# Rearranging the handover from block 2 to attention, the first new wq split, and the order of the output products

**Trace summary.** One profiled execution on the slowest core, in us unless ns is written; L12 is line 12 of the kernel. 1 busy time (PEld: TensorE's weight loads), 2 busy tenths in 40 slices (PEclk: granted clock), 3 DMA queues, 4 the chain that ended last, 5 costly groups with the idle time before them and its releaser, 6 DMA issues.

```text
span 1337.5 us, 23874 instructions
## 1 busy us (share of the span) xinstructions
PE 1314.1 (98%) x7240; PEld 1139.0 (85%) x7240; DVE 997.6 (75%) x2232; ACT 773.5 (58%) x1561; POOL 913.3 (68%) x1097
## 2 busy tenths in 40 slices
PE   8999999989999999999999999999999999999998
PEld 6788877878888888888888888888888888888886
DVE  4644431868888888888788888888888888887876
ACT  4744310366665666666666666666666666655564
POOL 0333143478897778777877887788778777877762
PEclk9999999989999999999999999999999999999999
DMA  8666575335666555656565555556555655555545
GB/s 197 221 235 214 196 266 184 75 120 172 157 163 183 144 159 157 199 146 166 151 185 159 152 166 175 167 154 174 165 162 152 183 150 165 155 143 144 143 158 189
DMA packets 266216, 225.62 MB, mean 169 GB/s; under 512 B 149254, under 2 KB 226183, under 8 KB 262919
## 3 DMA queue, kind: packets, MB, share of 16 engines
q1 hardware_dynamic: 262024, 190.91, 49.9%
q0 software_dynamic: 4096, 33.56, 7.3%
HBM read 185.07 MB, written 72.89 MB: 193 GB/s over the span
## 4 chain that ended last, share of the span: by engine, by line
PE 89%; DVE 5%; issue 2%; POOL 1%; ACT 1%; DMA 1%; SPq 0%; DVEq 0%; POOLq 0%; ACTq 0%
PE ps L1308 26%; PE ps L1310 26%; PE ps L1309 26%; PE ps L1585 6%; PE ps L1495 2%; POOL prob L688 1%; PE ps L1330 1%; DVE w_lo L962 1%; PE ps L1501 1%; DVE prob L1234 0%; DVE prob_turned L1192 0%; PE ps L1408 0%; DMA xT<-in_xT 0%; PE ps L1407 0%; DVE wq_lo L962 0%
## 5 line engine op out<-in xcount | busy, mean ns | idle before, releaser
L1234 DVE CUSTOM_DVE_ANT_0 prob<-ps,row_mask,neg_scale 128x640 f32<-128x640 f32 x256 | 223.8, 883 | 57.2 <-PE ps L1310 51.3
L909 ACT ACTIVATE prob<-prob,neg_max 128x640 f32<-128x640 f32 x256 | 213.0, 832 | 76.4 <-DVE neg_max L1234 76.0
L688 POOL TENSOR_SCALAR prob<-prob,row_inv 128x640 f32<-128x640 f32 x256 | 202.6, 805 | 43.0 <-DVE row_inv L1242 39.5
L655 POOL TENSOR_TENSOR pT_lo<-pT_lo,pT_hi 128x1024 fp32r<-128x1024 f32 x63 | 152.3, 2417 | 77.2 <-ACT pT_hi L709 77.2
L592 POOL DMA_DIRECT2D kv_rows<-in_kv x128 | 62.7, 490 | 150.2 <-issue 107.9
L1308 PE MATMUL ps<-kT_hi,qT_hi 128*128 128x320 f32 x512 | 159.4, 311 | 2.8 <-DVE kT_lo L962 2.1
L1310 PE MATMUL ps<-kT_hi,qT_lo 128*128 128x320 f32 x512 | 158.8, 310 | 0.0
L1309 PE MATMUL ps<-kT_lo,qT_hi 128*128 128x320 f32 x512 | 158.8, 310 | 0.0
L1308 PE MATMUL ps<-pT_hi,v_hi 128*128 128x512 f32 x320 | 131.4, 411 | 0.0
L709 ACT ACTIVATE qT_hi<-ps 128x512 fp32r<-128x512 f32 x64 | 38.4, 601 | 158.5 <-PE ps L1495 158.5
L1310 PE MATMUL ps<-pT_hi,v_lo 128*128 128x512 f32 x320 | 126.3, 395 | 0.0
(11 more groups left out here) (248 smaller groups left out, 3775.6 us busy)
## 6 DMA issues: line engine op xcount, KB each, us to landing
kv_rows<-in_kv POOLq DMA_DIRECT2D x128, 256.0 KB, 4.6
prob_rows<-prob_turned SPq DMA_DIRECT2D x63, 512.0 KB, 2.6
pT_lo<-prob_rows SPq DMA_DIRECT2D x252, 128.0 KB, 2.8
k_in<-kv_rows SPq DMA_DIRECT2D x256, 64.0 KB, 3.2
v_in<-kv_rows SPq DMA_DIRECT2D x64, 256.0 KB, 3.6
wq_in<-in_wq SPq DMA_DIRECT2D x32, 384.0 KB, 4.3
row_mask<-mask_rows SPq DMA_DIRECT2D x64, 160.0 KB, 3.7
w_in<-in_w SPq DMA_DIRECT2D x9, 1024.0 KB, 5.9
```

What stands on the lines that cost most here:

```text
L655: gp.tensor_tensor(late(pTl), f32(late(pTl)), f32(late(pTh)), ALU.subtract).then_inc(s_ll, 1)
L688: gp.tensor_scalar(prob[:, h, :], prob[:, h, :], row_inv[:, h:h + 1], 1.0, ALU.mult, ALU.mult).then_inc(s_pn, 1)
L909: act.activation(prob[:, h, :], prob[:, h, :], ACT.Exp, bias=neg_max[:, h:h + 1], scale=-1.0, accum_out=row_sum[:, h:h + 1]).then_inc(s_e, 1)
L1234: dve.tensor_tensor_reduce(out=prob[:, h, :].rearrange("p (k n) -> p k n", k=2), in0=ps[:, bank:bank + 2, 0:KHALF], in1=row_mask[u][:].rea ...
```

**Old kernel.**

- median of 3 runs (lowest to highest): 1337.74 us (1335.81 to 1337.76)
- profiled execution / its span: 1339.2 us / 1337.5 us
- busy: TensorE, VectorE, ScalarE, GpSimd: 98%, 75%, 58%, 68%
- 250 to 260, 260 to 270 us: TensorE busy, granted clock: 9.90 us, 1.00; 10.00 us, 1.00
- 270 to 280 us: 7.53 us, 0.91
- 280 to 290 us: 8.58 us, 0.92
- 290 to 300 us: 8.88 us, 0.83
- 340 to 600 us: 257.02 us, 1.00
- 600 to 900 us: 300.00 us, 1.00
- late products of a steady step: 531.53 to 532.93 us
- TensorE's waits in the first step: second xs, lo / probabilities, three / oT_lo: 0.66 / 1.18 / 0.71 us

**Task.**

```python
x = x + lora_mlp(x, W_gate, W_up, W_down, A_*, B_*, lora_indices)       # block 1: silu(gate) * up, down, F = 1376
x = x + moe_lora(x, language_ids, W, Wr, A, B)                          # block 2: base + 2 * top-2 gated LoRA, 8 experts
x = x + paged_attention(x, Wq, Wk, Wv, Wo, norms, caches, table, lens)  # block 3: see below
x = x + einsum('bij,bkj->bik', x, weight[adapter_ids])                  # block 4

def paged_attention(x, ...):
    q, k, v = x @ Wq.T, x @ Wk.T, x @ Wv.T          # 32 / 8 / 8 heads of 128
    q, k = rope(rmsnorm(q, q_norm_w), pos), rope(rmsnorm(k, k_norm_w), pos)
    k_all, v_all = concat(k_cache[block_table], k), concat(v_cache[block_table], v)
    probs = softmax(where(valid, q @ k_all.T * D ** -0.5, -1e30))
    return (probs @ v_all) @ Wo.T
```

**Patch.**

- VectorE reduces the first angle before the gates and the second one between the gates and the gated products; it splits the first wq before it adds the first half of block 2, ropes the first query before it adds the second half, and turns the first keys and ropes the first key after that.
- ScalarE copies the hi part of the first wq between the gates' exponential and their transposes, and the hi parts of wo and of the second xs before the first projection; the copies of the first query, the first keys and the new key are placed among the eight seeds.
- GpSimd makes the lo parts of the second xs and of wo before the first rotation. The second xs and the first rope terms have buffers of their own.
- TensorE projects row 0 ahead of the last chunk of block 2, and turns the query ahead of the transposes of x.
- In the last row of group 0, VectorE splits chunks 2 and 3 of the next wq after the fourth masking, and TensorE projects keys and values with them after the late products.
- The products with oT_hi all come before those with oT_lo, and only those wait for it. The lo part of b_up is made after the first of its two hi copies.

```diff
...
         x2 = [pair(f"x2_{c}", hi, lo, [P, T])
-              for c, (hi, lo) in enumerate(((115712, 77824), (81920, 53248), (57344, 97280), (45056, 49152)))]
+              for c, (hi, lo) in enumerate(((115712, 77824), (81920, 53248), (57344, 97280), (36864, 176128)))]
         hgh, hgl = pair("hg", 89088, 93184, [P, T])
...
         v = [pair("v0", 74752, 77312, [P, KC, D]), pair("v1", 79872, 82432, [P, KC, D])]
+        xs1 = pair("xs1", 40960, 43008, [P, C, S])
+        q_terms0 = [at("q_a0", 172032, [P, QH, D], F32), at("q_b0", 174080, [P, QH, D], F32)]
         xs_of = [pair("xs_even", 64768, 66816, [P, C, S]), pair("xs_odd", 84992, 87040, [P, C, S])]
...
+        def first_new_wq(g, b):
...
+            return is_step(g, 0) and is_row(b, B - 1)
...
                         sp.wait_ge(s_wqd, g * 64 + 32)
+                    if c == 2 and g == 1:
+                        sp.wait_ge(s_q, 2)
                     sp.dma_start(wq_in[w][:, c], ap["wq"][g, :, c]).then_inc(s_wqd, 16)
...
             sp.wait_ge(s_mst, 16)
+            store_xs(0, xs0)
+            store_xs(1, xs1)
             sp.wait_ge(s_r1, 2 * C)
...
             load_mask(1, 1)
-            store_xs(0, xs0)
-            store_xs(1, xs_of[1])
             sp.wait_ge(s_page[1], (B - 2) * NPP * 16)
...
                         sp.wait_ge(s_xst, 64)
+                        sp.wait_ge(s_qtt, 1)
                     else:
...
                 gp.wait_ge(s_qab, n + 1)
-                gp.tensor_tensor(q_rot[:], q_a[:], q_b[:], ALU.add).then_inc(s_qr, 1)
+                terms = q_terms0 if is_step(n, 0) else (q_a, q_b)
+                gp.tensor_tensor(q_rot[:], terms[0][:], terms[1][:], ALU.add).then_inc(s_qr, 1)
...
             xs_lo(0, 0, xs0)
-            normed_key(0)
+            xs_lo(1, 1, xs1)
+            split_wo(0, 0, range(QH))
             gp.wait_ge(s_mst, 16)
             rotate(0)
+            query_scale(0)
+            normed_key(0)
             keys(0)
-            query_scale(0)
             values(0, 0)
-            xs_lo(1, 1, xs_of[1])
-            split_wo(0, 0, range(QH))
...
             act.activation(route[:, 5, :, 0], route[:, 4, :, 0], ACT.Exp).then_inc(s_gexp, 1)
+            act.wait_ge(s_wqd, 64)
+            for c in range(C):
+                copy(wq[0][0][:, c], wq_in[0][:, c]).then_inc(s_wqh, 1)
             for t in range(2):
...
-            split_wq(0, 0, range(C))
...
             act.activation(angle[:, 5], angle[:, 3], ACT.Sin).then_inc(s_sin, 1)
+            split_wo(0, 0, range(QH))
             act.wait_ge(s_r1, C)
             xs_hi(0, 0, xs0)
+            xs_hi(1, 1, xs1)
+            square_queries(0)
...
+            def seed_acc(b):
+                act.wait_ge(s_xtt, b + 1)
+                copy(acc[:, b, :], ps[:, b % 4, :]).then_inc(s_seed if b + 1 < B else s_acc, 1)
...
+            act.wait_ge(s_l1, 2 * C)
             project(0, 0)
+            act.wait_ge(s_qtt, 1)
+            copy(qTh[:], ps[:, 4, :]).then_inc(s_qth, 1)
+            for b in range(2):
+                seed_acc(b)
+            keys(0)
+            for b in range(2, 6):
+                seed_acc(b)
+            act.wait_ge(s_knt, 1)
+            copy(kTh[:, L:], ps[:, 5, 2 * D:3 * D]).then_inc(s_knh, 1)
+            for b in range(6, B):
+                seed_acc(b)
             values(0, 0)
-            square_queries(0)
-            for b in range(B):
-                act.wait_ge(s_xtt, b + 1)
-                ins = copy(acc[:, b, :], ps[:, b % 4, :]).then_inc(s_seed if b + 1 < B else s_acc, 1)
-            keys(0)
-            queries(0)
-            xs_hi(1, 1, xs_of[1])
-            split_wo(0, 0, range(QH))
...
             def split_b_up(f, r):
-                dve.wait_ge(s_bh, f * 2 + 2)
+                dve.wait_ge(s_bh, f * 2 + 1)
                 lo(b_up[r][part(2)], b_in[:, one(f)].rearrange("p o j w n -> p (o j) w n"),
...
             bias, logit, top, eq1, gap, gexp, w_a, w_b, eq2, gate = (route[:, k] for k in range(10))
+            n_freq = D // 2
...
+            def reduced(k, quarter):
...
+            link(dve.tensor_tensor(angle[:, 0], pos[:].unsqueeze(2).to_broadcast([P, B, n_freq]),
+                                   inv_freq[:].unsqueeze(1).to_broadcast([P, B, n_freq]), ALU.mult))
+            reduced(2, 0.25)
             link(dve.tensor_tensor(bias, experts, lang[:].unsqueeze(2).to_broadcast([P, B, E]), ALU.is_equal))
...
-            n_freq = D // 2
...
-            def reduced(k, quarter):
...
-            link(dve.tensor_tensor(angle[:, 0], pos[:].unsqueeze(2).to_broadcast([P, B, n_freq]),
-                                   inv_freq[:].unsqueeze(1).to_broadcast([P, B, n_freq]), ALU.mult))
-            reduced(2, 0.25)
+            reduced(3, 0.0)
             for t in range(2):
...
-            reduced(3, 0.0)
+            split_wq(0, 0, range(C))
             add_block2(0)
-            split_wq(0, 0, range(C))
...
                 dve.tensor_tensor(rope[:, :, k + 1, n_freq:], sin, w1, ALU.mult).then_inc(s_rope, 1)
-            add_block2(1)
...
                 q = ps[:, 4, :].rearrange("p (h d) -> p h d", d=D)
+                q_c, q_s = q_terms0 if is_step(n, 0) else (q_a, q_b)
                 dve.wait_ge(s_sq, n + 1)
-                dve.tensor_tensor(q_a[:], q, tab[:, 0:1, :].to_broadcast([P, QH, D]), ALU.mult)
-                dve.tensor_tensor(q_b[:, :, 0:half], q[:, :, half:], tab[:, 1:2, 0:half].to_broadcast([P, QH, half]), ALU.mult)
-                dve.tensor_tensor(q_b[:, :, half:], q[:, :, 0:half], tab[:, 1:2, half:].to_broadcast([P, QH, half]),
+                dve.tensor_tensor(q_c[:], q, tab[:, 0:1, :].to_broadcast([P, QH, D]), ALU.mult)
+                dve.tensor_tensor(q_s[:, :, 0:half], q[:, :, half:], tab[:, 1:2, 0:half].to_broadcast([P, QH, half]), ALU.mult)
+                dve.tensor_tensor(q_s[:, :, half:], q[:, :, 0:half], tab[:, 1:2, half:].to_broadcast([P, QH, half]),
                                   ALU.mult).then_inc(s_qab, 1)
...
+            dve.wait_ge(s_rope, 2)
+            dve.memset(ps[:, 6, :], 0.0).then_inc(s_pv, 1)
+            rope_q(0, 0)
+            add_block2(1)
             dve.wait_ge(s_r1, 2 * C)
-            dve.wait_ge(s_rope, 2)
...
-            dve.memset(ps[:, 6, :], 0.0).then_inc(s_pv, 1)
+            keys(0, 0)
             rope_k(0, 0, 0)
-            rope_q(0, 0)
-            keys(0, 0)
             queries(0)
...
                 masked(1)
-                if is_step(g, 0) and is_row(b, B - 1):
-                    split_wq(g + 1, 1 - w, (3,))
                 if not last:
...
                 else:
-                    rope_k(n, shifted(b, 1), 1 - u)
+                    if first_new_wq(g, b):
+                        split_wq(g + 1, 1 - w, (2, 3))
+                    else:
+                        rope_k(n, shifted(b, 1), 1 - u)
                     turn_late(n)
                     attended(n)
+                    if first_new_wq(g, b):
+                        rope_k(n, shifted(b, 1), 1 - u)
                     rope_q(n, shifted(b, 1))
...
                     w3_lo(0)
-                split_wq(g + 1, 1 - w, (1, 2) if wq_split_late(g, b) else pieces(g, b)[0])
+                split_wq(g + 1, 1 - w, (1,) if wq_split_late(g, b) else pieces(g, b)[0])
...
             for t in range(2):
+                pe.wait_ge(s_bh, 2 * t + 2)
                 pe.wait_ge(s_bl, t + 1)
...
                             up(f, r, t, w, c)
+                        pe.wait_ge(s_bh, f * 2 + 2)
                         pe.wait_ge(s_bl, f + 1)
...
                 ins.then_inc(s_hT, 1)
-            for t in range(2):
+            def block2_out(t):
                 for k in range(C):
+                    if t == 1 and k == C - 1:
+                        pe.wait_ge(s_r1, C)
+                        pe.wait_ge(s_xsl, 1)
+                        pe.wait_ge(s_wql, C)
+                        project_q(0, range(C), xs0)
+                        project_kv(0, range(C), xs0)
                     bank = 4 * (1 - t) + k
...

...
-            def project_out(w):
+            def project_out_hi(w):
                 for h in range(QH):
-                    ins = mm3(ps[:, 7, :], both((oTh, oTl), cut(h)), both(wo[w], h), h == 0, h == QH - 1)
+                    for k in range(2):
+                        pe.matmul(ps[:, 7, :], oTh[:, cut(h)], wo[w][k][:, h], start=h == 0 and k == 0, stop=False)
...
+            def project_out_lo(w):
+                for h in range(QH):
+                    ins = pe.matmul(ps[:, 7, :], oTl[:, cut(h)], wo[w][0][:, h], start=False, stop=h == QH - 1)
                 ins.then_inc(s_wo, 1)
-            pe.wait_ge(s_xsl, 1)
-            for c in range(C):
-                pe.wait_ge(s_wql, c + 1)
-                project_kv(0, (c,), xs0)
-            project_q(0, range(C), xs0)
...
-            pe.wait_ge(s_r1, 2 * C)
+            block2_out(0)
+            block2_out(1)
+            turn_queries(0)
             for b in range(B):
```

(42 more changed lines are left out.)

**Predicted.** TensorE was taken to bound the kernel, busy 98% of the span. From 1337.7 us, 5 us at the handover and 2.5 us from smaller waits, 7.5 in all, gave 1330.2 us, range 1326.5 to 1335.

**Effect.** About level: a run takes 0.43% less time than it did.

The changed kernel takes 1331.86 us (median of 6 runs, 1331.06 to 1332.88) against 1337.68 us before (6 runs), a ratio of 0.9957 with a 95% interval of 0.9944 to 0.9969: 5.8 us less. The profiled execution has a span of 1330.1 us, 7.4 less than that of before, whose own execution lay 1.5 us above its median.

What follows compares the result with a forecast made beforehand.

Steps and rivals of the forecast that it cites:

- the handover from block 2 to attention: Block 2 into the first attention step: second xs and wo split done before the step; gain 5 us.
- the three smaller edits: Waits for the next wq's lo part, oT_lo and b_up: together 2.5 us more gain.
- a slow stretch that was counted: At the first step's start: a slow-clock stretch of about 1.5 us left behind it.
- late inputs and the lower clock: First attention step: excess of 6.6 us from late second xs, late probabilities and matmuls at the lower clock.
- the step would start no earlier: First attention step: ScalarE's copies after the query transposes put its start at 278 again, from about 272.
- the 6 counted: ScalarE before the first step: ten copies, eight seeds plus the queries' and keys', at 0.605 us each.
- b_up's wait: TensorE waits 1.5 us once for b_up; the earlier subtraction takes back about 1.
- The oT_lo wait: oT_lo costs TensorE 2.2 us in four waits, 0.7 of them in the first step.
- The wait for the next wq: End of group 0: matmuls wait 1.1 us for the lo part of the next wq.
- 1341 us: Slower case: first step delayed 5 us, slow clock 3 us more, key's turn stalled 2 us; slower 0.06.

**Why the prediction was right, and where its steps missed.**

The time, 1331.86 us, lies in the range of 1326.5 to 1335 around the predicted 1330.2, and the main cause is the one forecast: the handover from block 2 to attention. **The gain is made in the first attention step, which fell from 21.05 to 15.42 us (-5.63); with the handover rearranged alone, the step took 15.60 us and the kernel 4.6 us less than before.** By the medians the time missed the forecast by 1.7 us: the handover brought 4.6 us for 5 counted, and the three smaller edits on top of it 1.2 (1333.09 to 1331.86) for 2.5 counted. That the handover came so near its 5 us is in part luck, as a slow stretch that was counted did not come and waits for the rotated query that were not counted did.

- *That late inputs and the lower clock made the first step long.* Right, and each was measured. With GpSimd's lo parts of the second xs and of wo put back behind its other work, TensorE waited 1.10 us for that xs and 1.19 us for probabilities, and the step took 3.07 us more. With the gap ahead of the scores stretched from 1.14 to 2.12 us, the twelve score products took 3.25 us and not 1.86, and the step 1.40 us more. If the two add up, 1.2 of the 5.63 us are left, and no run changed these alone. In the kernel before, a wait of 0.71 us for oT_lo and a second stretch at the lower clock lie there: the twelve products with wo took 4.23 us (granted clock 0.69 on average from 290 to 295 us), against 2.86 with the handover rearranged alone.
- *That a slow-clock stretch of about 1.5 us would be left in the step.* Wrong: in the changed kernel the granted clock is 1.00 throughout. The gap ahead of the scores shrank from 2.10 to 1.14 us, which had not been worked out. The new wait for the rotated query, 0.60 us, took part of this back, so the gain of the step came out at 5.6 us and not 5.
- *That the step would start no earlier, because ten copies on ScalarE follow the query's transposes.* The length was right (41.88 us from the logits' transpose, 41.72 before), the reason only in part. The ten copies and the new key's ran from 271.17 to 276.49, 5.3 us and not the 6 counted, but TensorE waited 1.07 us for the query that they follow. The early subtractions on GpSimd and the rope tables on VectorE slowed each other (0.69 to as much as 1.78 us for one of VectorE's); with GpSimd's work late, and so without that overlap, the step began 1.42 us earlier.
- *That the three smaller edits (products that need oT_lo last, a later split of the next wq, an earlier lo part of b_up) bring 2.5 us.* This is the term that was mis-sized: 1.2 us on top of the handover. b_up's wait gave the 1.0 us counted (1.5 to 0.5). The oT_lo wait went, but the rotated query comes no sooner: in the first step and in the last two steps of group 0, 0.71, 0.65 and 0.70 us of waiting for oT_lo before stand against 0.60, 0.50 and 0.69 for the query after. The wait for the next wq moved from one of 1.1 us to two of 1.0 together, and the last row of group 0 took 18.45 to 19.19 us in four kernels with the new split, 18.86 and 18.87 in two without. The three edits alone, in the kernel before, took 2.5 us off it (1.1 to 3.6), of which their rows show about 1.4; the rest stays open.
- *That the step could come 5 us later, with 3 us of slow clock and a stall of 2 us in the last row of group 0, and give 1341 us.* These terms on top of 1330.2 make 1340.2. None of them came: the way from the logits' transpose to the step took 0.16 us more, the clock stayed at 1.00, and that row took 0.33 us more.

On VectorE and GpSimd, "SBUF — State Buffer" of the Trainium skill (section "Who interferes with whom") says that a VectorE instruction with two SBUF inputs contends with a GpSimd instruction that reads SBUF, and that one with at most one, outside the "2-port perf modes", does not. The trace agrees: the rope tables (two SBUF inputs) go from 0.69 to 1.67 and 1.78 us, and GpSimd's subtractions from 1.27 to 1.71, while GpSimd's first rotation of the query took its usual time (1.27 us, 1.29 on average) beside VectorE's additions with one input in SBUF and one in PSUM.

**What to carry to other kernels.**

Where an engine is busy for 98% of the span, look for the few steps that are longer than their neighbours, and price each wait there with the clock that follows it: a gap of 2.1 us cost another 1.4 us in the matmuls behind it. Letting products start without a late input pays only if the next input behind them is ready before they end: here the rotated query was not, and the wait of 0.71 us for oT_lo became one of 0.60 for the query. Look at when the second-latest input comes before counting the first one's wait as won. Work moved into an idle stretch of GpSimd is not free if VectorE reads two SBUF operands there at the same time.

**What the runs showed of the hardware that was not expected.**

- TensorE's clock fell to the lower of its two levels (2.4 and 1.2 GHz) after gaps of 2.10, 2.12 and 2.13 us that followed 4 to 5 us of transposes, in the kernel before, the one with the longer gap, and the one with the three small edits. It stayed at 1.00 behind gaps of 1.14, 1.15 and 1.41 us at the same place.
- In the kernel before it fell a second time after three short waits for probabilities (1.18 us together) and 0.71 us for oT_lo within 4 us. Behind 1.19 us of such waits, with 0.57 us for the rotated query 4 us later (GpSimd's work late), or 0.72 us for oT_lo alone (the handover alone), it stayed at 1.00.
- The overlap of GpSimd's subtractions with VectorE's made both slower, VectorE's by up to 2.6 times (1.78 / 0.69) and GpSimd's by 1.3 (1.71 / 1.27).
